# Mixture of experts, two passes: gate steps of token blocks 2 and 3 set apart in VectorE's order, and the layer-norm work behind each block split over four halves

### Which function is being tuned?

```python
def _layernorm(x, axis=-1, eps=1e-05):
    m = jnp.mean(x, axis=axis, keepdims=True)
    v = jnp.var(x, axis=axis, keepdims=True)
    return (x - m) / jnp.sqrt(v + eps)
...
def _L1_ffn_ref(x, gate_w, gate_bias, w1, w2, w3, sw1, sw2, sw3):   # DIM 128, INTER 256, E 8, TOPK 2
    def _mlp(x, w1, w2, w3):
        h = jax.nn.silu(x @ w1.T) * (x @ w3.T)
        return h @ w2.T
    scores = jax.nn.softmax(logits.astype(jnp.float32), axis=-1)     # logits = xt @ gate_w.T
    biased = scores + gate_bias
    _, indices = jax.lax.top_k(biased, TOPK)
    weights = jnp.take_along_axis(original_scores, indices, axis=1)
    combine = (jax.nn.one_hot(indices, E, dtype=weights.dtype) * weights[..., None]).sum(axis=1)
    y = jnp.zeros_like(xt)
    for e in range(E):
        y = y + _mlp(xt, w1[e], w2[e], w3[e]) * combine[:, e:e + 1]
    z = _mlp(xt, sw1, sw2, sw3)
    return (y + z).reshape(shape)
...
x = x + _L1_ffn_ref(_layernorm(x, axis=-1), ...)
x = x + _L1_attn_b_ref(_layernorm(x, axis=-1), ...)
x = x + _L1_ffn_ref(_layernorm(x, axis=-1), ...)
```

### Which lines change?

The layer-norm moments are cut in two functions, sums and spreads. In the experts' VectorE list, the add of block b stays six halves behind its end, the sums follow in the seventh, the spreads in the eighth, and the normalisation of the block before in the tenth; the last block keeps them together. GpSimd's rstd of a block moves from nine halves behind the end to eleven. The gate steps of block 2 stand in halves 5, 8, 10 and 11 and those of block 3 in 20, 24, 28 and 32, in both passes. The turns of the combine weights of blocks 2 and 3 move from halves 11 and 15 to 15 and 47, and the waits on TensorE that guard bank 7 move with them.

```diff
         def ln_moment(dve, k, g):
+            ln_sums(dve, k, g)
+            ln_spreads(dve, k, g)
+
+        def ln_sums(dve, k, g):
...
             ins.then_inc(ln_stats, 1)
+
+        def ln_spreads(dve, k, g):
             dve.wait_ge(ln_stats, 4 * k + g + 1)
...
-        WT_AT = {1: 9, 2: 11, 3: 15}
+        WT_AT = {1: 9, 2: 15, 3: 47}
         LN_AT, GATE_AT = 5, 7
+        STEP_AT = {5: (2, 1), 8: (2, 2), 10: (2, 3), 11: (2, 4), 20: (3, 1), 24: (3, 2), 28: (3, 3), 32: (3, 4)}
...
                 for d in range(G - 1):
-                    if rep == 0 and m == ends[d] + LAG + 6:
+                    if rep == 0 and m == ends[d] + LAG + 8:
                         ln_rstd_group(pool, 6, d)
...
                 dve.tensor_tensor(xg, bank[6 + b % 2].rearrange("p (t n) -> p t n", t=4), xg, ALU.add
                                   ).then_inc(x_ready, 1)
-                ln_follow(dve, k + 1, b)
...
-                if 5 <= m <= 8:
-                    gate_steps(dve, rep, 2, (m - 4,))
-                if 9 <= m <= 12:
-                    gate_steps(dve, rep, 3, (m - 8,))
+                if m in STEP_AT:
+                    part, step = STEP_AT[m]
+                    gate_steps(dve, rep, part, (step,))
                 for b in range(G):
                     if m == ends[b] + LAG + 3:
                         add(b)
+                    if rep == 0 and m == ends[b] + LAG + 4:
+                        ln_sums(dve, k + 1, b)
+                    if rep == 0 and m == ends[b] + LAG + 5:
+                        ln_spreads(dve, k + 1, b)
+                    if rep == 0 and b and m == ends[b] + LAG + 7:
+                        ln_normalise(dve, k + 1, b - 1)
             moe_low(dve, rep, NHALF - 1)
             add(G - 1)
+            ln_follow(dve, k + 1, G - 1)
...
                     pe.wait_ge(g_wTd, 4 * rep + part)
+                if part == 3:
+                    pe.wait_ge(x_ready, 4 * k + 2)
                 gate_turn(pe, rep, part, bank[7])
...
                     elif b == 1:
-                        pe.wait_ge(g_wTd, 4 * rep + 4)
+                        pe.wait_ge(g_wTd, 4 * rep + 3)
                     else:
+                        if b == 3:
+                            pe.wait_ge(g_wTd, 4 * rep + 4)
                         pe.wait_ge(x_ready, 4 * k + b - 1)
```

### Where does the old version spend its time?

One profiled execution on the slowest core, in us unless ns is written; L12 is line 12 of the kernel. 1 busy time (PEld: TensorE's weight loads), 2 busy tenths in 40 slices (PEclk: granted clock), 3 DMA queues, 4 the chain that ended last, 5 costly groups with the idle time before them and its releaser, 6 DMA issues.

```text
span 1329.0 us, 22496 instructions
## 1 busy us (share of the span) xinstructions
PE 1236.2 (93%) x8522; PEld 878.9 (66%) x8522; DVE 923.0 (69%) x2148; ACT 719.1 (54%) x1085; POOL 502.8 (38%) x527
## 2 busy tenths in 40 slices
PE   7898999999778979799999999899997999999998
PEld 4222222222658667688888888778775899987886
DVE  6788778777676868955657666676664566767665
ACT  4888999998232328433233333365554443465554
POOL 5222153247624246332233333246653000055554
PEclk9999999999688989799999999999998999999999
DMA  3053834000100013000000000130100000112200
GB/s 76 25 78 66 122 70 56 1 2 1 41 1 1 1 41 131 1 2 1 2 1 2 1 2 2 64 120 28 45 1 1 1 1 1 64 31 99 74 7 16
DMA packets 18732, 42.54 MB, mean 32 GB/s; under 512 B 4352, under 2 KB 9696, under 8 KB 17120
## 3 DMA queue, kind: packets, MB, share of 16 engines
q1 hardware_dynamic: 17776, 40.90, 12.3%
q10 hardware_dynamic: 848, 0.21, 0.1%
HBM read 35.20 MB, written 5.90 MB: 31 GB/s over the span
## 4 chain that ended last, share of the span: by engine, by line
PE 72%; DVE 13%; ACT 7%; issue 5%; POOL 3%; POOLq 0%; ACTq 0%; DVEq 0%
PE pair L1855 12%; PE pair L2016 6%; PE pair L654 6%; ACT arena L457 5%; PE pair L639 5%; PE pair L1653 5%; PE pair L2222 4%; PE pair L1687 4%; PE pair L2195 3%; PE pair L1621 3%; PE pair L1729 2%; PE pair L1675 2%; PE pair L1712 2%; PE pair L1717 2%; PE pair L1693 2%
## 5 line engine op out<-in xcount | busy, mean ns | idle before, releaser
L457 ACT ACTIVATE arena<-pair 128x1024 f32<-128x1024 f32 (+3 forms) x320 | 259.2, 933 | 24.0 <-PE pair L639 23.5
L544 DVE TENSOR_SCALAR arena<-arena 128x1024 f32<-128x1024 f32 (+3 forms) x320 | 200.5, 648 | 51.1 <-ACT arena L457 48.1
L1855 PE MATMUL pair<-rounded 128*128 128x512 f32 x864 | 222.1, 393 | 0.0
L1926 POOL TENSOR_TENSOR arena<-arena 128x512 f32<-128x512 f32 x128 | 165.6, 1295 | 128.9 <-ACT arena L1865 128.0
L1855 PEld LDWEIGHTS pair<-rounded 128*128 128x128 f32 x864 | 161.3, 189 | 34.1 <-ACT arena L1865 0.4
L1882 DVE TENSOR_TENSOR pair<-pair,arena 128x512 f32<-128x512 f32 x144 | 100.4, 698 | 93.8 <-POOL arena L1926 89.6
L654 PE MATMUL pair<-arena 128*9 128x512 f32 (+3 forms) x1280 | 147.7, 533 | 3.2 <-DVE arena L544 1.5
L639 PEld LDWEIGHTS pair<-rounded 36*128 36x128 f32 x640 | 53.0, 185 | 139.6 <-ACT arena L457 102.3
L639 PE MATMUL pair<-rounded 36*128 36x512 f32 (+1 forms) x640 | 126.7, 451 | 15.1 <-DVE rounded L533 5.5
L1435 POOL TENSOR_TENSOR arena<-arena 128x512 f32<-128x512 f32 x64 | 80.3, 1286 | 158.2 <-ACT rounded L1471 150.1
L1865 ACT ACTIVATE arena<-pair 128x512 f32<-128x512 f32 x144 | 86.1, 598 | 95.1 <-PE pair L1855 94.4
(11 more groups left out here) (335 smaller groups left out, 2213.3 us busy)
## 6 DMA issues: line engine op xcount, KB each, us to landing
arena<-combine SPq DMA_DIRECT2D x32, 512.0 KB, 6.1
rounded<-split_parts SPq DMA_DIRECT2D x36, 192.0 KB
arena<-in_G_w SPq DMA_DIRECT2D x3, 1152.0 KB, 10.3
split_parts<-rounded SPq DMA_DIRECT2D x8, 384.0 KB, 3.7
split_parts<-rounded SPq DMA_DIRECT2D x8, 192.0 KB, 2.1
x<-in_x SPq DMA_DIRECT2D x4, 256.0 KB, 4.6
arena<-in_C_wqkT SPq DMA_DIRECT2D x1, 1024.0 KB, 4.8
arena<-in_C_wnat SPq DMA_DIRECT2D x1, 1024.0 KB, 4.8
```

The source lines that it names most:

```text
L457: act.activation(pring[:, r % 6, :, c:NB], home[m][:, :, c:NB], ACT.Exp, scale=float(1.0 / np.sqrt(np.float32(DQK)))).then_inc(a_exp, 1)
L544: dve.tensor_scalar(pring[:, r, :, c:NB], pring[:, r, :, c:NB], 1.0 / top, top, ALU.max, ALU.min).then_inc(a_clip, 1)
L1855: ins = pe.matmul(bank[mm % 2] if a == 0 else bank[2 + mm % 4], source[:, GI * e + P * i:GI * e + P * (i + 1)], xr[:, v, NB * b:NB * (b + ...
L1926: pool.tensor_tensor(g_s[:, mm % 3, :], g_s[:, mm % 3, :], weights_of(rep, b)[:, e - 1, :], ALU.mult).then_inc(g_sw, 1)
```

### What were the times without the change?

| | |
|---|---|
| median of 3 runs | 1330.47 us (1329.85 to 1330.71) |
| the profiled execution, its own time | 1330.75 us |
| its span | 1329.0 us |
| PE, DVE, ACT, POOL busy over the span | 93%, 69%, 54%, 38% |
| 970 to 987 us: PE, DVE, ACT, POOL busy of 17.00 | 15.61, 11.66, 8.96, 9.57 us |
| 1205 to 1316 us: PE busy of 111.00 | 111.00 us |
| PE waiting for L1887 (`moe_low`), 850 to 1003 us | 6.9 us in 5 waits, longest 2.3 |
| PE waiting for L1887, 1172 to 1316 us | 1.8 us in 2 waits, longest 1.1 |
| the four L144 of block 1 in rep 0, together | 0.38 us |
| POOL L1926 (`moe_gpsimd`), one | 1.29 us |

### What did the forecast say?

TensorE was taken as the bound in both expert passes, idling only where VectorE's guests make moe_low late. Layer norm 2.8 + exponential 1.5 + other gate holes 1.4 - 0.2 = 5.5 us off, giving 1325.0 us, range 1323.6 to 1328.0.

### What happened to the run time?

The kernel needs nearly the same time, 0.21% more.

| | before | after |
|---|---|---|
| median of 8 runs each | 1330.89 us | 1334.68 us |
| lowest run | 1329.85 us | 1331.94 us |
| the profiled execution, its own time and span | 1330.75, 1329.0 us | 1334.06, 1332.3 us |
| ratio to before, 95% interval | | 1.0021 [1.0011, 1.003] |

The change made the kernel slower by 0.2%, where 5.5 us less was forecast. (One execution of the changed kernel took 4352.76 us, a disturbed one; the ratio leaves it out, and the median of the other seven is 1334.25 us.)

The account below looks back on a forecast made before the run.

Parts of the forecast that it names:

- The layer norm: Behind blocks 1 and 2: at most 1.8 us of layer norm in a half, so both TensorE losses vanish, 2.8 us off.
- The exponential: Block 3's exponential waited 0.78 us for gate step 0, queued behind block 2's step 2; moving that step gains 0.75 us per pass.
- The other gate holes: TensorE's remaining 0.7 us per pass, from eight gate steps in a row on VectorE; apart, they give 1.4 us for both passes.
- a cushion of 2.34 us: About 2.34 us of VectorE's extra work in a half that the pipeline swallows before TensorE loses time: 3.72 less 1.38 us.
- The rest of the path: All 5.5 us saved were taken to lie on TensorE's path and come off the total, giving 1325.0 us.
- The late turn of block 3's weights at half 47: Nine halves, about 18 us, suffice for transfers; otherwise GpSimd starves at half 56, 5 us per pass, about 1335 us; slower 0.03.
- 0.2 us coming back at half 24: Rep 0, half 24: a gate step of about 1.5 us beside sums of 0.87, just at the cushion, may cost 0.2 us.

### Why was the prediction wrong?

The forecast was 5.5 us less (1325.0), and the kernel came out 0.2% slower, 1334.68 us against 1330.89 (about 2.8 us by the ratio). The main cause is the new places of the gate steps: with only that half of the change the kernel took 1336.08 us (+0.35%, about +4.7 us), and this cancels the layer-norm half, which alone took 1327.31 us (-0.33%, about -4.4 us). What makes the sum slower rather than even is TensorE's clock between the passes. In the traces the whole change adds up like this: the layer norm -3.45 us, the gate steps +1.85 in pass 0 (its -1.60 less the layer norm's part) and +1.96 in pass 1 (forecast -2.7 for both), the way between the passes +3.63 (forecast 0).

- **The layer norm, forecast at -2.8 us: right, and under-sized.** Splitting it removed both holes behind blocks 1 and 2; alone it shortened pass 0 by 3.45 us. The term was read from TensorE's recorded idle time, 1.38 us per hole, and a hole cost 1.7. The three matmul records behind a wait take longer too (0.98 against 0.84 us), which is less than half of the difference; the rest isn't explained.
- **The exponential, forecast at -0.75 us per pass with 0.35 left: right in mechanism.** Gate step 0 no longer queues behind step 2, the exponential starts when its table is loaded, and in pass 0 the wait behind it fell from 1.13 to 0.35 us. In pass 1 one of 0.86 us remains, with up to 0.35 us gained at that half.
- **The other gate holes, forecast at -0.7 us per pass because the eight steps in a row "are now apart": this is the step that failed.** Apart, they did not vanish: with the change a pass has four waits for `moe_low` in the reach of the gate where it had two, 2.76 us recorded in pass 0 against 1.84, and 3.25 in pass 1 against 1.83, and pass 1 is 1.96 us longer. The only price that the forecast had for a step was about 1.5 us, against a cushion of 2.34 us. In the changed kernel step 3 of block 3 takes 2.9 us: its first operation falls into a GpSimd product and ends with it, and its last falls into the next product and waits again, 0.85 and 1.11 us for operations of 0.19. GpSimd is busy 1.29 us of every 2.04, so a step of 1.3 us finds no gap to fit in. The steps of block 2 are hit in the same way (1.15, 0.84 and 0.94 us in pass 1), and behind them stand the holes of 0.91 and 0.77 us. In pass 1, three gate operations were held up before, by 1.6 us in all, and nine after, by 6.0 us.

  Even the hole of 0.71 us before stood behind such an operation (1.00 us), and not only behind a long row. And the row had one advantage: around the exponential GpSimd has no product (for 3.42 us before, in pass 1), and step 3 of block 2 ran there with every operation at 0.19 us or less; in the changed kernel no step 1 to 4 stands in that stretch (3.16 us), and VectorE idles for the last 1.8 us of it. With block 3's steps moved into halves in which GpSimd has no product, step 3 took 1.3 us, the hole of 0.71 us went in both passes (from half 17 on, 1.0 us less in pass 1 and 1.4 in pass 0), and the kernel took 1329.86 us, 0.16% faster than before. The delay of the operations is shown; that it makes each of the holes behind block 2's steps is read from their order in time, since no run moved those steps alone.

The Trainium skill, page "SBUF — State Buffer", section "Who interferes with whom", says that a VectorE instruction with two SBUF inputs contends with a GpSimd instruction that reads SBUF, that the later one blocks until the first has ended, and that a reduction does not contend. By that rule the trace agrees: the delayed operations are all gate operations with two SBUF inputs, they end within 0.05 us of the product's end, and the reduction at 1237.41 us kept 0.19 us although a product had just begun. `moe_times` and `moe_low` have one input in PSUM and keep 0.70 and 0.68 us.

- **The rest of the path, taken as carried through one to one: wrong.** Between the passes TensorE has 3.8 us idle for the last layer-norm group and 2.9 us for the first exponential of the softmax, in both kernels. Its granted clock fell during the first idle time or right at its end to the lower level, for about 7 us before and 10 after, and in the changed kernel once more during the second, for about 7. The way grew by 3.63 us in these traces, more than pass 0 had won (1.60). With surplus matmuls in the idle places, cut to the idle time, the clock of the changed kernel stayed up, its way took 165.63 us, and its time fell by about 3.2 us, to 1331.06. The other traces fall in line: 168.02 and 168.13 us with about 7 us at the lower level (before, layer norm alone), 168.45 with 10 (gate alone), 169.29 with 10 and 3 (block 3's steps in the idle halves), 171.65 with 10 and 7 (the whole change). So the longer first fall cost little, and the second most. Why the clock fell twice in the whole change, and again twice with block 3's steps in the idle halves, but once in each half of the change, stays open: the idle times around it are nearly the same (3.3 to 3.8 and 2.9 us), only their place in time differs. Of the runs without a trace only the mean clock of the whole run is on record. It is 0.964 to 0.969 (mean 0.966) over seven runs of the changed kernel and 0.967 to 0.971 (mean 0.969) over 22 of the kernel before, so it was lower in general; where it fell in them wasn't seen.
- **The late turn of block 3's weights at half 47, the forecast's way to a slower kernel: harmless.** GpSimd's product never ran late in block 3, and no wait of TensorE stands there.
- **0.2 us coming back at half 24: about right.** In pass 0 of the whole change two groups of down matmuls stand 2.32 us apart there, where 2.04 is usual, with 0.12 us of it recorded as idle; with the sums and spreads directly behind the add, in the gate half alone, it was a wait of 0.89 us.

### What carries over to other kernels?

Price a VectorE guest with the GpSimd operations it runs beside: small operations with two SBUF inputs each can cost the rest of a product, and a chain longer than GpSimd's gap can be hit twice, so put it where GpSimd is idle rather than spread it evenly. Move one guest at a time: here one half of the change won 0.33% and the other lost 0.35%. An idle time of some microseconds on TensorE can cost time again in the clock behind it, and a few surplus matmuls in it, sized by the records, can give this back.

### What did the runs show of the hardware?

- A 128x32 tensor-tensor operation on SBUF took 0.19 us, and up to 1.33 us when it began inside a GpSimd product of 1.29 us (1.15 in the changed kernel, 1.33 in three variants of it); in the cases shown it ended with the product. Reductions beside the same products kept 0.19 us.
- A recorded idle time of 1.38 us on TensorE cost 1.7 us.
- Around the same idle time of 3.8 us the lower clock lasted about 7 us in one kernel and 10 in another, and around the same 2.9 us it fell in two of five unfilled traces (before, layer norm alone and gate alone kept it; the whole change lost it, and so did the change with block 3's steps in the idle halves, more briefly).
- In the changed kernel, surplus matmuls that fit the waits took about 3 us off the time (ratio to before 0.9997 in place of 1.0021); about twice as many gave nothing (1.0019).
